# Softmax shift taken from the row maxima of the head before

## The diff under test

The exponentials take their shift from a new tile, nMu, which is written once a head as min(nM, 0) from what nM then holds: the maxima of the head before (zeros in the first head). The reduction of a block is still done, but behind the block's exponentials, and its result is read in the next head. The scores of block rb now also wait for the reduction of block rb - 2, which reads the same PSUM slot. eMb, eMf and eNg read nMu.

```diff
+    nMu = sb("nMu", [128, 16], F32, sml + 2688)
...
+    A("G", lambda g: g.memset(nM[:, :], 0.0), 1, lane="g")
...
+        A("V", lambda v: v.tensor_scalar_min(nMu[:, :], nM[:, :], 0.0), 1)
+        vnmu = M("V")
         vq = M("V")
         exp_done = [0] * 16
+        vm_marks = [0] * 16
...
-                war = [("S", exp_done[rb - 2] if rb >= 2 else 0)]
+                war = ([("S", exp_done[rb - 2]), ("V", vm_marks[rb - 2])]
+                       if rb >= 2 else [])
...
-                    war = [("S", exp_done[6]), ("S", exp_done[7])]
+                    war = [("S", exp_done[6]), ("S", exp_done[7]),
+                           ("V", vm_marks[6]), ("V", vm_marks[7])]
...
-                    war = [("S", exp_done[rb - 2])]
+                    war = [("S", exp_done[rb - 2]), ("V", vm_marks[rb - 2])]
...
-            A("V", lambda v, rb=rb, pofs=pofs: v.reduce_max(
-                nM[:, rb:rb + 1], PS[:, pofs:pofs + 512], axis=AX.X,
-                negate=True), 1, [("T", ta)])
-            vm = M("V")
...
             A("S", lambda s, rb=rb, pofs=pofs: s.activation(
                 Ei[:, rb, :], PS[:, pofs:pofs + 1024], AF.Exp,
-                bias=nM[:, rb:rb + 1], scale=1.0,
+                bias=nMu[:, rb:rb + 1], scale=1.0,
                 accum_out=S1[:, rb:rb + 1]), 1,
-              [("V", vm)] + ([("T", prev_y2T)] if rb == 0 else []))
+              [("T", ta)] + ([("T", prev_y2T), ("V", vnmu)] if rb == 0 else []))
...
             exp_done[rb] = M("S")
+            A("V", lambda v, rb=rb, pofs=pofs: v.reduce_max(
+                nM[:, rb:rb + 1], PS[:, pofs:pofs + 512], axis=AX.X,
+                negate=True), 1, [("S", exp_done[rb])])
+            vm_marks[rb] = M("V")
...
-        A("S", lambda s: s.activation(eMb[:, :], nM[:, :], AF.Exp, bias=0.0,
+        A("S", lambda s: s.activation(eMb[:, :], nMu[:, :], AF.Exp, bias=0.0,
```

More of the change, by code:

```diff
@@ L366, in build @@
                 if rb == 8:
-                    war = [("S", exp_done[6]), ("S", exp_done[7])]
+                    war = [("S", exp_done[6]), ("S", exp_done[7]),
+                           ("V", vm_marks[6]), ("V", vm_marks[7])]
                 elif rb == 9:
                     war = [("S", exp_done[7]), ("V", prev_fbcV), ("T", prev_y2T),
-                           ("S", trv[1])]
+                           ("S", trv[1]), ("V", vm_marks[7])]
                 else:
-                    war = [("S", exp_done[rb - 2])]
+                    war = [("S", exp_done[rb - 2]), ("V", vm_marks[rb - 2])]
             def afn(t, h=h, rb=rb, pofs=pofs, width=width):
@@ L383, in build @@
             ta = M("T")
-            A("V", lambda v, rb=rb, pofs=pofs: v.reduce_max(
-                nM[:, rb:rb + 1], PS[:, pofs:pofs + 512], axis=AX.X,
-                negate=True), 1, [("T", ta)])
-            vm = M("V")
-            if rb == 15:
-                vm15 = vm
             A("S", lambda s, rb=rb, pofs=pofs: s.activation(
                 Ei[:, rb, :], PS[:, pofs:pofs + 1024], AF.Exp,
-                bias=nM[:, rb:rb + 1], scale=1.0,
+                bias=nMu[:, rb:rb + 1], scale=1.0,
                 accum_out=S1[:, rb:rb + 1]), 1,
-              [("V", vm)] + ([("T", prev_y2T)] if rb == 0 else []))
+              [("T", ta)] + ([("T", prev_y2T), ("V", vnmu)] if rb == 0 else []))
             if rb >= 8:
@@ L397, in build @@
                     escr[:, :], PS[:, pofs + 1024:pofs + 2048], AF.Exp,
-                    bias=nM[:, rb:rb + 1], scale=1.0,
+                    bias=nMu[:, rb:rb + 1], scale=1.0,
                     accum_out=S2[:, rb:rb + 1]), 1)
             exp_done[rb] = M("S")
+            A("V", lambda v, rb=rb, pofs=pofs: v.reduce_max(
+                nM[:, rb:rb + 1], PS[:, pofs:pofs + 512], axis=AX.X,
+                negate=True), 1, [("S", exp_done[rb])])
+            vm_marks[rb] = M("V")
+            if rb == 15:
+                vm15 = vm_marks[rb]
         sexp_all = M("S")
-        A("S", lambda s: s.activation(eMb[:, :], nM[:, :], AF.Exp, bias=0.0,
+        A("S", lambda s: s.activation(eMb[:, :], nMu[:, :], AF.Exp, bias=0.0,
                                       scale=consts[:, C_NEG1:C_NEG1 + 1]), 1)
         semb = M("S")
-        A("S", lambda s: s.activation(eMf[:, :], nM[:, :], AF.Exp, bias=0.0,
+        A("S", lambda s: s.activation(eMf[:, :], nMu[:, :], AF.Exp, bias=0.0,
                                       scale=consts[:, C_NEG1:C_NEG1 + 1]), 1)
         semf = M("S")
-        A("S", lambda s: s.activation(eNg[:, :], nM[:, :], AF.Exp, bias=0.0, scale=1.0), 1)
+        A("S", lambda s: s.activation(eNg[:, :], nMu[:, :], AF.Exp, bias=0.0, scale=1.0), 1)
         seng = M("S")
```

## What the kernel has to compute

```python
xn = layernorm(x)
w = (xn @ W.T) split into heads
q = rms_norm(w, g1); k = rms_norm(w, g2); v = rms_norm(w, g3)
att = q @ k.T / sqrt(128)
score = softmax(att, axis=-1) + softmax(att, axis=-2)
s = (score @ v) @ W
g = silu(ffn(xn))          # gate, up and down products, int8 weights
out = x + s * g
```

## Baseline

| | before |
|---|---|
| time, median of 2 (lowest, highest) | 3561.95 us (3512.2, 3611.7) |
| time of the profiled execution | 3433.32 us |
| its span, slowest core (all cores) | 3431.8 us (3409.5 to 3431.8) |
| mean granted TensorE clock of that core | 0.834 |
| busy: TensorE / VectorE / ScalarE | 2535.4 / 736.6 / 818.4 us |
| L384 reduction, 128x512, x256 | 177.1 us, 692 ns each |
| L390 exponential, 128x1024, x256 | 285.2 us, 1114 ns each; idle before it 167.5 us, of that 155.5 us released by L384 |
| L376 score matmuls x768 | 337.1 us; idle before them 262.1 us |
| share of the chain that ended last: L384 / L390 / L396 / L376 | 3% / 6% / 2% / 5% |

### Profiler output for the unedited kernel

One profiled execution on the slowest core, in us unless ns is written; L12 is line 12 of the kernel. 1 busy time (PEld: TensorE's weight loads), 2 busy tenths in 40 slices (PEclk: granted clock), 3 DMA queues, 4 the chain that ended last, 5 costly groups with the idle time before them and its releaser, 6 DMA issues.

```text
span 3431.8 us, 30178 instructions; the slowest of 8 cores (3409.5 to 3431.8 us)
## 1 busy us (share of the span) xinstructions
PE 2535.4 (74%) x11176; PEld 1032.5 (30%) x11176; DVE 736.6 (21%) x1395; ACT 818.4 (24%) x1290; POOL 138.1 (4%) x221
## 2 busy tenths in 40 slices
PE   2778766666666666658899999666759999967574
PEld 0333322222222122213344444222224444422221
DVE  0222233343333333321122222001012222200101
ACT  2555445534553554430010101000000101000000
POOL 0000000000000000000000000111100000011010
PEclk9888866666667666768899999898989999999898
DMA  8111000000000000024333332555553333254554
GB/s 160 38 49 50 1 1 1 1 1 0 1 1 1 1 1 1 1 30 93 123 147 147 147 148 98 211 180 208 183 219 149 147 147 147 98 208 174 205 175 143
DMA packets 56306, 329.21 MB, mean 96 GB/s; under 512 B 4961, under 2 KB 4961, under 8 KB 43873
## 3 DMA queue, kind: packets, MB, share of 16 engines
q0 software_dynamic: 48384, 285.23, 23.9%
q1 hardware_dynamic: 7778, 42.05, 3.4%
HBM read 197.24 MB, written 12.58 MB: 61 GB/s over the span
## 4 chain that ended last, share of the span: by engine, by line
PE 51%; DMA 24%; ACT 11%; DVE 7%; issue 6%; ACTq 0%; DVEq 0%; POOLq 0%; POOL 0%; PEldq 0%; SPq 0%
DMA wdb<-wd_in 20%; PE PS L610 13%; PE PS L616 13%; PE PS L263 7%; ACT Ei L390 6%; PE PS L376 5%; PE PS L435 4%; PE PS L487 4%; PE PS L537 3%; DVE nM L384 3%; ACT escr L396 2%; DMA whT<-wt_in 2%; DVE vv L425 1%; ACT rnT L346 1%; DMA ws_lo<-ws_in 1%
## 5 line engine op out<-in xcount | busy, mean ns | idle before, releaser
L675 PE MATMUL PS<-wdb,fuse 128*128 128x512 bf16 x2048 | 532.5, 420 | 268.8 <-DMA wdb<-wd_in 244.6
L376 PE MATMUL PS<-rnT,rnTq 128*128 128x512 bf16 x768 | 337.1, 579 | 262.1 <-ACT Ei L390 116.9
L610 PE MATMUL PS<-xnT_lo,wgb 128*128 128x512 bf16 x2048 | 467.0, 381 | 23.1 <-DVE outs_t L706 19.1
L616 PE MATMUL PS<-xnT_lo,wub 128*128 128x512 bf16 x2048 | 462.9, 379 | 0.0
L675 PEld LDWEIGHTS PS<-wdb,fuse 128*128 128x128 bf16 x2048 | 208.5, 106 | 592.7 <-issue 421.5
L390 ACT ACTIVATE Ei<-PS,nM 128x1024 bf16<-128x1024 f32 x256 | 285.2, 1114 | 167.5 <-DVE nM L384 155.5
L610 PEld LDWEIGHTS PS<-xnT_lo,wgb 128*128 128x128 bf16 x2048 | 201.3, 98 | 269.4 <-issue 30.6
L629 ACT ACTIVATE guscr<-PS,sgv 128x512 f32<-128x512 f32 x128 | 88.0, 687 | 796.6 <-PE PS L616 796.5
L616 PEld LDWEIGHTS PS<-xnT_lo,wub 128*128 128x128 bf16 x2048 | 200.4, 98 | 241.6
L384 DVE TENSOR_REDUCE nM<-PS 128x1 f32<-128x512 f32 x256 | 177.1, 692 | 408.0 <-PE PS L376 406.3
L634 DVE TENSOR_SCALAR guscr<-PS,suv 128x512 f32<-128x512 f32 x128 | 96.1, 751 | 697.3 <-ACT guscr L629 697.3
(11 more groups left out here) (86 smaller groups left out, 1341.2 us busy)
## 6 DMA issues: line engine op xcount, KB each, us to landing
wdb<-wd_in POOLq DMA_DIRECT2D x128, 1024.0 KB, 5.3
wgb<-wg_in POOLq DMA_DIRECT2D x32, 2048.0 KB, 7.6
wub<-wu_in POOLq DMA_DIRECT2D x32, 2048.0 KB, 12.2
x_t<-x_in SPq DMA_DIRECT2D x16, 1024.0 KB, 5.8
whT<-wt_in POOLq DMA_DIRECT2D x8, 1024.0 KB, 16.1
xr_t<-x_in SPq DMA_DIRECT2D x8, 1024.0 KB, 6.5
out<-outs_t SPq DMA_DIRECT2D x8, 1024.0 KB, 3.9
ws_lo<-ws_in POOLq DMA_DIRECT2D x4, 1024.0 KB, 12.9
```

The source lines that it names most:

```text
L376: last = t.matmul(PS[:, pofs + 512 * n: pofs + 512 * (n + 1)], rnTq[:, 128 * rb:128 * (rb + 1)], rnT[:, 512 * n:512 * (n + 1)], start=True ...
L610: last = t.matmul(PS[:, pg:pg + 512], wgb[wbi][:, k, 128 * ib:128 * (ib + 1)], xnT_lo[:, k, 512 * sp:512 * (sp + 1)], start=(k == 0), stop ...
L616: last = t.matmul(PS[:, pu:pu + 512], wub[wbi][:, k, 128 * ib:128 * (ib + 1)], xnT_lo[:, k, 512 * sp:512 * (sp + 1)], start=(k == 0), stop ...
L675: last = t.matmul(PS[:, pofs + 512 * n:pofs + 512 * (n + 1)], fuse[:, ic, 256 * tp + 128 * tb2:256 * tp + 128 * (tb2 + 1)], wdb[wbi][:, u, ...
```

## Timing with the edit

Faster: a run takes 0.98% less time than it did.

| | before | after |
|---|---|---|
| time, median | 3433.89 us (10 executions, with the two of the table ahead) | 3406.04 us (11) |
| lowest | 3424.12 us | 3395.47 us |
| ratio, 95% interval | | 0.9902 [0.9885, 0.992] |
| span of the profiled execution, slowest core | 3431.8 us | 3399.5 us |
| mean granted TensorE clock of that core | 0.834 | 0.843 |

By the ratio the kernel is 1% faster, some 33 us. The ratio compares undisturbed executions alone: in 5 of the 11 after, one die ran at a lower clock and took longer, and by their times the same holds of 2 of the 10 before (the two of the table ahead), so the two medians lie only 28 us apart.

What follows compares the result with a forecast made beforehand. Inside a head, a loop of waits through one PSUM slot was taken to bound the blocks; 0.84 - 0.27 = 0.57 us a head, some 9 us, took 3562 to about 3553 us. Predicted: 3550 us, between 3445 and 3615.

Steps and rivals of the forecast that it cites:

- The loop of waits through one PSUM slot: Blocks inside a head: exponentials in one slot stay 3.38 us apart; the reduction remains in the loop.
- The start of a head: Ahead of the first exponential: 0.84 us earlier, less 0.27 us for the new minimum, some 9 us in 16 heads.
- The last reduction: End of a head: moved behind the last exponential, it runs beside the small exponentials before the scaling and costs nothing.
- The sum: Over 16 heads: 0.57 us a head, some 9 us or 0.3%, from 3562 to about 3553 us.
- The clock: Two products of each head: slower matmul pace, some 5 us more each, 160 us in all; chance of slower 0.04.
- The range: Whole kernel: 3550 us, between 3445 and 3615, set by the spread of the timed and profiled executions.

## Looking back

### Why the prediction was right on the waits and wrong on the sum

The main cause of the gain is TensorE's clock in the two products that end each head (30.9 of the 39.6 us that a core's 16 heads lost in the mean), and what moved the clock is in the main the length of the head, not the place of the reductions. With the old order kept, but with block 0's reduction left out and one small operation added, so that the first exponential of a head starts some 0.6 us earlier, as in the changed kernel, the kernel took 3403.8 us, ratio 0.9896 [0.9848, 0.9944], where the change itself gave 0.9902. With the new order kept and two small operations put ahead of the scores, which cost 0.80 us a head, the ratio was 0.9973 [0.9947, 0.9999]. The two kinds of product matmuls were busy 154.2 and 135.2 us before and 140.7 and 113.3 us after.

- The loop of waits through one PSUM slot keeps its period when the reduction moves from ahead of the exponential to behind it. Right: 3.38 us before and after, and 598.8 and 598.6 us for the exponentials of 16 heads.
- The start of a head wins 0.84 us and pays 0.27 us for the new minimum, 9 us in all. Right: from the first transposes to the first exponential the traces give 94.1 us before and 85.9 us after, 8.2 us less in 16 heads.
- The last reduction runs beside the small exponentials and costs nothing. Right: in the head shown it ended at 938.86 us and the scaling began at 938.97, and in both kernels the first product starts 3.91 us after the last large exponential.
- The sum then took the rest of the head as unchanged. This step failed: it put the change in the products at nothing. The two products of each head went from 149.3 and 130.2 us to 137.8 and 110.8 us in 16 heads, 30.9 us, nearly four times the term that I had counted. Before, about two heads in three were slow: in the head shown the clock rose from 1.2 to 2.4 GHz 5.8 us into the first product and fell back to 1.2 GHz as the second began, for 3.4 us. After, it rises 3.2 us into the first in the head shown, and no second product runs at the lower clock in any head of any core.
- The clock stood in the prediction, but only as a way to a slower kernel, and I put it aside because the work just ahead of the products is the same. The argument does not hold: heads with the same instructions took 64.8 or 68.4 us in one and the same trace before the change. What differed was the moment of the head at which the clock changed. The lengths of several heads, laid side by side, would have shown it; the head that I read (9.92 us for 32 matmuls) was one of the 68 us kind.
- The range was set from the wrong level. I took the median of two executions, 3562 us, as the level and set the low end at 3445, above the profiled execution's 3433. Repeated, the kernel before has a median of 3433.89 us, so the profiled one was the typical one. This step alone puts the measured time outside my range: the 9 us of the sum, taken from 3434, give 3425 us, also below 3445, while the measured gain of 33 us taken from 3562 gives 3529 us, inside it.

The Trainium skill, "TensorE: Matmul & The Clock Gate", section "What's actually happening", says that the monitor behind the clock runs freely and does not restart with the kernel, so that the point where matmuls turn fast depends on where the first of them falls. By that rule a product that starts earlier meets the rise later, and the traces agree: with 0.28 us of work taken from every head of the changed kernel, the head's length moved by only 0.04 us (64.89 to 64.85), because the first product took 0.22 us longer. The same section holds that the cost of such ramps is under 1% of a typical kernel. Here the measurement decides otherwise: at the pace of the fastest second product (6.92 us for 32 matmuls) both products of 16 heads would take 221.4 us, and before they took 279.5, a difference of 58 us or 1.7% of the span; after the change the same difference is 27 us, 0.8%.

What stays open: with the new order and two small operations added, the start of a head was 0.29 us longer than before the change, and the heads still took 66.7 us against 67.4. Whether that is the order's own small share, or only another mixture of slow and fast heads, was not separated. Nor was it tried why the down products after the heads took 11.6 us more; they took 783.0 us in the mean of the cores before, 794.7 after, and between 785.8 and 795.5 us in the profiles of the four other variants, so they differ by several microseconds among kernels that have the same code there.

### What to carry to other kernels

Where a kernel repeats a stage some tens of microseconds long with pauses of TensorE in it, lay several repeats side by side and read the granted clock in each: two kinds of length with the same instructions mean that a small shift can be worth more, or less, than the wait that it removes. Moving an operation inside a closed loop of waits changed only the ends of the loop here (598.8 and 598.6 us for the exponentials of 16 heads), and that part could be summed from the rows. To tell a clock effect from a structural one, keep the structure and change the length by a small dummy operation, and the reverse.

### What the runs showed of the hardware

- The clock made steps of small changes: 0.28 us less at the start of a head changed its mean length by 0.04 us, while 0.80 us more than in the changed kernel changed it by 1.85 us (64.89 to 66.74), and 1.65 us more by 2.48 us (to 67.37).
- Heads on different cores fell into the same series of lengths. Before the change the later heads of cores 0, 3 and 5 went 64.8, 68.4, 68.2 us in turn; after it those heads stay between 64.7 and 65.2 us.
- In the 2.6 us between the two products TensorE was busy for 1.07 us in both kernels, at a granted clock of 1.0. The 3.5 us behind them ran at 0.53 before; after the change the clock was 1.00 there.
